# A convolution fed by a transform: first and last steps in orders of their own, a shared transform, and batch norm values ahead of a barrier

### Which function is being tuned?

```python
def reference(x, g_pos, g_neg, bias, input_factor, output_factor, W, V, gamma, beta):
    # quantised 3x3 convolution with a cubic input, three weight sets, added to x
    v = dac(ln_over_channels(x) * input_factor)          # round(clip(., -1, 1) * 127) / 127 * 0.6
    v = jnp.pad(jnp.swapaxes(v, -2, -1), 1 pixel on each side)
    patches = unfold2d(v, 3, 3, 1, 1)
    fv = patches + 0.1 * patches ** 3
    g = g_pos - g_neg
    outs = [jnp.einsum('bctfyx,ocyx->btfo', fv, g[i]) for i in range(3)]
    mem = adc(outs[2]) + 4 * adc(outs[0]) + 2 * adc(outs[1])   # adc: round to 1/256, clip to +-16
    x = x + transpose(mem * output_factor + bias)
    # tokens: layer norm, times W, batch norm, then a recurrence over the 4096 tokens of an image
    t = to_tokens(x)
    Wx = einsum('bti,hi->bth', ln(t), W)
    Wx = (Wx - mean(Wx)) * rsqrt(var(Wx) + 1e-5) * gamma + beta     # over all images and tokens
    y_t = sigmoid(Wx_t + y_{t-1} @ V.T)
    return from_tokens(t + y)
```

### What was edited?

The guards for units outside 0 to 31 go, and with them the calls of `step` ahead of and behind the loop. In their place every engine has its own written list of what it does before the loop and after it, over a hundred calls for most engines. The loop starts at unit 4 instead of 5 and still covers 20 units; the order inside `step` changes too, on all five queues. For units 0 and 1 the transform is split: GpSimd makes the row differences and two pairs of components, ScalarE the multiples by 3, 2 and 4, VectorE the third pair. GpSimd also takes the three differences of the weights from VectorE. TensorE no longer waits for all twelve weight halves: each component waits for its own. Batch norm's scale and shift are computed at the end of phase 1, ahead of the barrier, and V is loaded at the start. Loads of the first inputs are reordered. The arithmetic stays the same.

```diff
-        LOOP0, LOOPS, BEFORE, AFTER = 5, 5, 6, 5
-        def run(eng, step):
-            for n in range(-BEFORE, LOOP0):
-                step(Unit(n))
+        LOOP0, LOOPS = 4, 5
+        def loop(eng, step):
             with eng.Fori(0, LOOPS) as i:
                 for n in range(LOOP0, LOOP0 + 4):
                     step(Unit(n, i))
-            for n in range(LOOP0 + 4 * LOOPS, UNITS + AFTER):
-                step(Unit(n))
...
# GpSimd, units 0 and 1 (transform() stays for the others)
+            def rows_apart(u, h):
+                nc.gpsimd.tensor_tensor(D[:, 0:n], wide[:, row + 2 * K:row + 2 * K + n], wide[:, row:row + n], ALU.subtract)
+            def pair_34(u, h):
+                nc.gpsimd.tensor_tensor(F[:, 3, 0:n], dd[:, :, 2 * K:3 * K], quads(o2, h, 1), ALU.add)
+                nc.gpsimd.tensor_tensor(F[:, 4, 0:n], dd[:, :, 2 * K:3 * K], quads(o2, h, 1), ALU.subtract)
+            def pair_05(u, h):
+                nc.gpsimd.tensor_tensor(F[:, 0:6:5, 0:n]..., dd[:, :, 2 * K:4 * K]..., quads(D4, h, 2)..., ALU.subtract)
-            for u in first_units:
-                for h in range(2):
-                    transform(u, h)
-                    for pair in ("12", "34", "05"):
-                        low(u, h, pair)
+            difference(0)
+            rows_apart(Unit(0), 0)
+            difference(1)
+            difference(2)
+            pair_34(Unit(0), 0)
+            pair_05(Unit(0), 0)
+            low(Unit(0), 0, "34")
...
# ScalarE, units 0 and 1
+            def thirds(u, h):
+                nc.scalar.activation(quads(T3, h, 2), inner_rows, ACT.Copy, scale=3.0)
+            def doubles(u, h):
+                nc.scalar.activation(quads(o2, h, 1), rows_of(D, h, 4, slice(K, 2 * K)), ACT.Copy, scale=2.0)
+            def fourfolds(u, h):
+                nc.scalar.activation(quads(D4, h, 2), rows_of(D, h, 4, slice(0, 2 * K)), ACT.Copy, scale=4.0)
...
# VectorE, units 0 and 1
+            def inner_rows(u, h):
+                nc.vector.tensor_tensor(quads(PQ, h, 2), dd[:, :, K:3 * K], quads(T3, h, 2), ALU.subtract)
+            def pair_12(u, h):
+                nc.vector.tensor_tensor(F[:, 1, 0:n], pq[:, :, K:2 * K], pq[:, :, 0:K], ALU.add)
+                nc.vector.tensor_tensor(F[:, 2, 0:n], pq[:, :, K:2 * K], pq[:, :, 0:K], ALU.subtract)
...
# TensorE
+            def weights_ready(u, k, c):
+                if u.is_(0) and k == 0:
+                    pe.wait_ge(s["weights_high"], HIGH_ORDER.index(c) + 1)
+                    pe.wait_ge(s["weights_low"], HIGH_ORDER.index(c) + 1)
-            transpose_q(a, 0)
-            transpose_q(a, 1)
+            transpose_q(Unit(0), 0)
             centre_w()
-            transpose_q(b, 0)
-            transpose_q(b, 1)
-            pe.wait_ge(s["weights_high"], COMPS)
-            pe.wait_ge(s["weights_low"], COMPS)
-            pe.wait_ge(s["wct_ready"], 1)
+            transpose_q(Unit(0), 1)
+            transpose_q(Unit(1), 0)
+            transpose_q(Unit(1), 1)
+            transpose_q(Unit(2), 0)
+            m1(Unit(0), 0)
+            m1(Unit(0), 1)
+            m3(Unit(0), 0)
+            m3(Unit(0), 1)
...
# VectorE, end of phase 1 (the same lines go from phase 2); ScalarE: Sqrt and the Sigmoid's table
+            nc.vector.memset(affine.eps[:, :], EPS_BN)
+            dve.wait_ge(s["bn_ready"], 2 * SLABS)
+            nc.vector.bn_aggr(mean_var[:, :], bn_sums[:, :, :].rearrange("p n s -> p (n s)")).then_inc(affine.params, 1)
...
+            nc.vector.tensor_tensor(shift[:, :], beta_col[:, :], shift[:, :], ALU.subtract).then_inc(affine.affine_ready, 1)
```

More of the change, by code:

```diff
@@ L125, in phase1 @@
         x_buf = carve(2 * SLAB).rearrange("c (s n) -> c s n", s=2)
+        raw_end = taken[0]
+        copies = carve(4 * TILE)
+        m1s, m3s, S_s, d = [copies[:, n * TILE:(n + 1) * TILE] for n in range(4)]
         wn = carve(2 * 4 * CH).rearrange("c (t k n) -> c t k n", t=2, k=4)
@@ L339, in step @@
                 store_t(U.at(-1), 0)
-                store_t(U.at(-1), 1)
-            for n in range(-BEFORE, UNITS + AFTER):
+                store_wx(U.at(-2), 0)
+                next_x_tok(U.at(5), 0)
+            for n in range(LOOP0, LOOP0 + 4 * LOOPS):
                 step(Unit(n))
+            store_t(Unit(22), 1)
+            store_wx(Unit(21), 1)
+            store_t(Unit(23), 0)
+            store_t(Unit(23), 1)
+            next_x_tok(Unit(28), 1)
+            store_wx(Unit(22), 0)
+            store_wx(Unit(22), 1)
+            next_x_tok(Unit(29), 0)
+            store_t(Unit(24), 0)
+            store_wx(Unit(23), 0)
+            store_t(Unit(24), 1)
+            next_x_tok(Unit(29), 1)
+            next_x_tok(Unit(30), 0)
+            store_wx(Unit(23), 1)
+            store_t(Unit(25), 0)
+            store_t(Unit(25), 1)
+            store_wx(Unit(24), 0)
+            next_x_tok(Unit(30), 1)
+            store_wx(Unit(24), 1)
+            store_t(Unit(26), 0)
+            store_t(Unit(26), 1)
+            store_wx(Unit(25), 0)
+            store_wx(Unit(25), 1)
+            store_t(Unit(27), 0)
+            store_t(Unit(27), 1)
+            store_wx(Unit(26), 0)
+            store_wx(Unit(26), 1)
+            store_t(Unit(28), 0)
+            store_t(Unit(28), 1)
+            store_wx(Unit(27), 0)
+            store_t(Unit(29), 0)
+            store_wx(Unit(27), 1)
+            store_wx(Unit(28), 0)
+            store_t(Unit(29), 1)
+            store_wx(Unit(28), 1)
+            store_t(Unit(30), 0)
+            store_t(Unit(30), 1)
+            store_wx(Unit(29), 0)
+            store_wx(Unit(29), 1)
+            store_t(Unit(31), 0)
+            store_wx(Unit(30), 0)
+            store_t(Unit(31), 1)
+            store_wx(Unit(30), 1)
+            store_wx(Unit(31), 0)
+            store_wx(Unit(31), 1)
             for h in range(2):
@@ new lines, in _ @@
+            low(Unit(0), 1, "05")
+            low(Unit(1), 0, "34")
+            pair_05(Unit(1), 0)
+            rows_apart(Unit(1), 1)
+            low(Unit(1), 0, "12")
+            low(Unit(1), 0, "05")
+            pair_34(Unit(1), 1)
+            pair_05(Unit(1), 1)
+            low(Unit(1), 1, "34")
+            low(Unit(1), 1, "12")
+            low(Unit(1), 1, "05")
+            transform(Unit(2), 0)
+            low(Unit(2), 0, "34")
+            low(Unit(2), 0, "12")
+            low(Unit(2), 0, "05")
@@ new lines, in _ @@
+            transform(Unit(2), 1)
+            low(Unit(2), 1, "12")
+            low(Unit(2), 1, "34")
+            low(Unit(2), 1, "05")
+            transform(Unit(3), 0)
+            residual(Unit(0), 0)
+            residual(Unit(0), 1)
+            low(Unit(3), 0, "34")
+            low(Unit(3), 0, "12")
+            low(Unit(3), 0, "05")
+            transform(Unit(3), 1)
+            low(Unit(3), 1, "12")
+            low(Unit(3), 1, "34")
+            low(Unit(3), 1, "05")
+            transform(Unit(4), 0)
@@ new lines, in _ @@
+            residual(Unit(1), 0)
+            low(Unit(4), 0, "05")
+            low(Unit(4), 0, "34")
+            low(Unit(4), 0, "12")
+            transform(Unit(4), 1)
+            residual(Unit(1), 1)
+            low(Unit(4), 1, "34")
+            low(Unit(4), 1, "12")
+            low(Unit(4), 1, "05")
+            transform(Unit(5), 0)
+            low(Unit(5), 0, "12")
+            low(Unit(5), 0, "05")
+            low(Unit(5), 0, "34")
+            transform(Unit(5), 1)
+            residual(Unit(2), 0)
@@ L440, in step @@
-                residual(U.at(-1), 1)
                 low(U.at(2), 1, "05")
-                low(U.at(2), 1, "12")
                 transform(U.at(3), 0)
-            run(pool, step)
+            loop(pool, step)
+            residual(Unit(22), 1)
+            low(Unit(26), 0, "34")
+            low(Unit(26), 0, "12")
+            low(Unit(26), 0, "05")
+            transform(Unit(26), 1)
+            residual(Unit(23), 0)
+            residual(Unit(23), 1)
+            low(Unit(26), 1, "12")
@@ new lines, in _ @@
+            low(Unit(26), 1, "05")
+            low(Unit(26), 1, "34")
+            transform(Unit(27), 0)
+            low(Unit(27), 0, "34")
+            low(Unit(27), 0, "12")
+            low(Unit(27), 0, "05")
+            transform(Unit(27), 1)
+            residual(Unit(24), 0)
+            low(Unit(27), 1, "34")
+            low(Unit(27), 1, "05")
+            low(Unit(27), 1, "12")
+            residual(Unit(24), 1)
+            transform(Unit(28), 0)
+            low(Unit(28), 0, "34")
@@ new lines, in _ @@
+            low(Unit(28), 0, "12")
+            low(Unit(28), 0, "05")
+            transform(Unit(28), 1)
+            residual(Unit(25), 0)
+            residual(Unit(25), 1)
+            low(Unit(28), 1, "34")
+            low(Unit(28), 1, "12")
+            low(Unit(28), 1, "05")
+            transform(Unit(29), 0)
+            low(Unit(29), 0, "34")
+            low(Unit(29), 0, "12")
+            low(Unit(29), 0, "05")
```

(229 more changed lines are left out.)

2451 lines of the change are left out of this document (1992 added, 459 removed).

### Where does the old version spend its time?

How to read it: one execution, slowest core, us unless ns; L and a number is a source line. 1 busy time by engine, 2 the same in 40 slices (tenths; PEclk the granted TensorE clock), 3 DMA queues, 4 the chain that set the end, 5 groups by cost and what they waited for, 6 DMA issues and landing times. The chain is left out here.

```text
span 1845.3 us, 31985 instructions
## 1 busy us (share of the span) xinstructions
PE 1619.0 (88%) x8898; PEld 960.3 (52%) x8898; DVE 1349.5 (73%) x4015; ACT 1257.3 (68%) x2826; POOL 1376.7 (75%) x947
## 2 busy tenths in 40 slices
PE   0006999999999999999999999999999997499984
PEld 0002455555555555555555555555555554488874
DVE  5535778888778878878878888888766555388874
ACT  3334677777777777777777777777766545399974
POOL 4745998888888888888888888888888312048657
PEclk9999999999999999999999999999999998599987
DMA  3011223322222232223333223332222223879998
GB/s 135 34 34 34 67 72 98 102 99 92 92 94 92 100 96 94 96 100 97 106 108 104 93 93 94 102 103 92 81 69 69 81 69 103 307 322 415 422 415 341
DMA packets 94981, 240.68 MB, mean 130 GB/s; under 512 B 5712, under 2 KB 72016, under 8 KB 88400
## 3 DMA queue, kind: packets, MB, share of 16 engines
q1 hardware_dynamic: 94800, 238.57, 36.1%
HBM read 137.89 MB, written 100.66 MB: 129 GB/s over the span
## 5 line engine op out<-in xcount | busy, mean ns | idle before, releaser
L1016 PE MATMUL bank<-arena,Uh 128*128 128x512 f16 x1728 | 551.7, 385 | 3.3 <-issue 1.3
L1016 PE MATMUL bank<-arena,Ul 128*128 128x512 f16 x864 | 332.3, 385 | 0.0
L1016 PE MATMUL bank<-H,Uh 128*128 128x512 f16 x864 | 331.3, 383 | 0.0
L1016 PE MATMUL bank<-L,Uh 128*128 128x512 f16 x864 | 331.3, 383 | 0.0
L1016 PE MATMUL bank<-H,Ul 128*128 128x512 f16 x864 | 331.3, 383 | 0.0
L1016 PEld LDWEIGHTS bank<-arena,Uh 128*128 128x128 f16 x1728 | 169.6, 98 | 199.5 <-issue 5.6
L420 POOL TENSOR_TENSOR arena<-arena 128x1024 f32<-128x1024 f32 x64 | 151.0, 2360 | 142.2 <-ACT arena L545 142.2
L831 DVE BATCH_NORM_STATS2 st_t<-bank 128x6 f32<-128x128 f32 x512 | 113.7, 284 | 181.5 <-PE bank L986 181.5
L1300 POOL TENSOR_TENSOR arena<-arena,y_w 128x2048 f32<-128x2048 f32 x32 | 145.1, 4549 | 126.7 <-ACT y_w L1321 120.8
L471 ACT ACTIVATE arena<-arena,nm_x,rk_x 128x128 int16<-128x128 f32 x512 | 204.1, 481 | 45.9 <-DVE arena L744 39.0
L1430 PE MATMUL zp<-y_w,vt 128*128 128x128 f32 x1152 | 202.3, 325 | 37.0 <-ACT y_w L1321 18.3
(11 more groups left out here) (109 smaller groups left out, 3393.5 us busy)
## 6 DMA issues: line engine op xcount, KB each, us to landing
arena<-in_x_tok SPq DMA_DIRECT2D x64, 512.0 KB, 3.3
arena<-in_x SPq DMA_DIRECT2D x64, 512.0 KB, 4.7
t_scratch<-arena SPq DMA_DIRECT2D x64, 512.0 KB, 3.3
wx_scratch<-arena SPq DMA_DIRECT2D x64, 512.0 KB, 2.9
arena<-t_scratch SPq DMA_DIRECT2D x16, 2048.0 KB, 14.9
out<-arena SPq DMA_DIRECT2D x16, 2048.0 KB, 18.2
wx_w<-wx_scratch SPq DMA_DIRECT2D x6, 2048.0 KB, 18.4
arena<-wx_scratch SPq DMA_DIRECT2D x6, 2048.0 KB, 14.7
```

The source lines that it names most:

```text
L1016: ins = nc.tensor.matmul(by_k(bank[u.pair(k)][:, :]), weights[:, c, g, tap, :], data, start=first and n == 0, stop=n == 3 * TAPS - 1, skip ...
```

### What were the times without the change?

| what | value |
| --- | --- |
| median of three runs | 1845.59 us (1844.54 to 1845.93) |
| the profiled execution's own time | 1847.15 us |
| its span in the trace | 1845.3 us |
| TensorE matmuls busy | 1619.0 us (88%) |
| GpSimd busy | 1376.7 us (75%) |
| VectorE busy | 1349.5 us (73%) |
| ScalarE busy | 1257.3 us (68%) |
| mean DMA rate | 130 GB/s; 307 to 422 GB/s in the last six fortieths of the span |

### What happened to the run time?

Faster: a run takes 3.4% less time than it did.

The changed kernel takes 1783.47 us (median of 4 runs, 1780.96 to 1785.13); the kernel before took 1845.76 us beside it (1844.54 to 1846.09). The ratio is 0.9663, with a 95% interval of [0.9646, 0.9679]: 62.3 us less. The profiled execution of the changed kernel has a span of 1782.9 us and a time of its own of 1785.13 us.

A forecast was written before the change was run, and what follows sets the result against it. The prediction took the convolution as bound by gap-free TensorE, with gains only at the two ends where it stands still. It summed 59 (net front) + 3 + 4 - 3 = 63 us, to 1783 us, range 1764 to 1806 us.

The forecast's parts named there:

- The main cause: Front, before the convolution: first matmul at about 85 to 90 us instead of 154.73 us, 67 us gained.
- what the early start gives back: Convolution: about 8 us return as stalls in units 0 to 3, and 3 us are set against the new loop.
- the tail: End of phase 1: the new order removes little of a serial chain of transposes; 4 us gained.
- the batch norm values: Barrier: the 3.56 us aggregate and what hangs on it hide under the last store's wait; about 3 us gained.
- The danger that the prediction named: Loop: new order leaves TensorE waiting 4 us in each of 20 units, giving 1863 us; slower had chance 0.03.

### Why the total was right although two of its terms were not

**The main cause, as predicted: the convolution begins 67.4 us earlier.** The prediction put the first convolution matmul at 85 to 90 us, for 67 us gained, by splitting the transform over three engines and by letting the convolution start ahead of transposes that belong to later units. It runs at 87.30 us instead of 154.73. Both reasons were tested. With units 0 and 1 transformed on GpSimd alone the first matmul came 15.1 us later and the kernel took 1816.09 us, 32.6 more than the changed one; with the split kept but two transposes of units 2 and 3 and all the weights ahead of the convolution again, it came 24.0 us later and the kernel took 1804.37 us, 20.9 more; with both undone, 40.0 us later and 1834.08 us, 50.6 of the 62.3 us that were gained. At the barrier between the phases the two parts cost 25.8 and 21.6 us, and together 47.7: they add.

Not all of that price is the front's. In both runs without the split TensorE was idle for over 14 us between 300 and 1400 us, instead of 6.6, behind stops of VectorE at one place of four turns of the loop, long after units 0 and 1. Why VectorE stops there is open. If these 7.5 us are taken off, the split is worth about 18 us at the barrier, and the two parts together about 40; that is an estimate.

**27.5 us of the early start come from neither part.** The kernel with both parts undone still began to convolve at 127.27 us, 27.5 us ahead of the kernel before. The traces suggest where those 27.5 us come from. Before, the tokens of units 2 and 3 were loaded one after another from 116.05 us on, and VectorE waited for each; it is VectorE's timeline of the kernel before:

```profile
119.42 1.64 DVE L714 BATCH_NORM_STATS2 st_x<-arena 128x6 f32<-128x128 f32 x8 [6.07 <-DMA arena<-in_x_tok]
...
128.42 1.64 DVE L714 BATCH_NORM_STATS2 st_x<-arena 128x6 f32<-128x128 f32 x8 [6.52 <-DMA arena<-in_x_tok]
...
138.59 1.65 DVE L714 BATCH_NORM_STATS2 st_x<-arena 128x6 f32<-128x128 f32 x8 [6.14 <-DMA arena<-in_x_tok]
...
151.02 1.65 DVE L714 BATCH_NORM_STATS2 st_x<-arena 128x6 f32<-128x128 f32 x8 [6.62 <-DMA arena<-in_x_tok]
```

The changed kernel issues loads of tokens from 19.7 to 81.2 us, and the one with both parts undone from 18.8 to 89.9 us. This reading is argued from the traces; no run put these loads back alone. The kernel with both parts undone finished its convolution only 1.5 us ahead of the kernel before. That does not make the 27.5 us worthless: it lost 26.0 us on the way, 18.4 as the changed kernel does (next point) and 7.6 to the waits behind VectorE in the loop.

**The term that was too small: what the early start gives back.** The prediction set 8 us of stalls in units 0 to 3 and 3 us for the new loop against the gain. From the first convolution matmul to the last, the changed kernel needs 1408.9 us instead of 1390.5: 18.4 us back. Of them 10.8 are new idle time of TensorE, near the 11 that the prediction allowed, in both places that it named: idle time grew from 4.66 to 11.01 us in the first 145 us and from 1.33 to 6.59 us in the 1100 us from 300 us on. Most of the stalls are waits for results of VectorE and ScalarE, and 2.8 us have no releaser in the profile, as the waits of TensorE from 80 to 1560 us show (us in total, times, longest):

```profile
PE bank L2441 <- DVE arena L1530: 36.1, 1, 36.1
...
PE bank L2486 <- DVE bank L1573: 4.9, 3, 3.4
PE bank L2486 <- ACT arena L765: 3.3, 3, 1.5
PE bank L2486 <- DVE bank L1608: 3.1, 2, 2.3
...
PE bank L2486 <- issue: 2.8, 4, 0.9
```

The first of them is the front itself. What was left out were 7.6 us of longer busy time: sixteen transposing matmuls that used to lie ahead of the convolution now lie inside it, sixteen matmuls of the tail lie there too, and the first 145 us run at a granted clock of 0.98 instead of 1.00. How the 7.6 us divide between these was not measured. No run put the loop's old order back either, so that it brought the stalls of the 1100 us is argued.

**The other term that was too small: the tail.** The prediction held it to be a serial chain of transposes that an order hardly shortens, and took 4 us. From the last convolution matmul to the barrier the time fell from 55.7 to 43.4 us. With the old order put back behind the loop alone this stretch was 53.8 us long again and the kernel took 1792.88 us, 9.4 more than the changed one. The chain was serial, but it began late, and more of it than needed stood at the end. Before, the last unit's residual reached TensorE 14.4 us after the last convolution matmul (1545.23 to 1559.67), now 6.7 us after it (1496.16 to 1502.87); the first line is TensorE's before, the second after:

```profile
1559.67 1.09 PE L986 MATMUL bank<-ident,arena 128*128 128x128 f32 x4 [2.38 <-issue]
```

```profile
1502.87 0.63 PE L2458 MATMUL bank<-ident,arena 128*128 128x128 f32 x4
```

From there to the end of ScalarE's last copy it took 27.8 us before and 22.9 now. So that copy ends 29.6 us behind the last convolution matmul instead of 42.2. The last piece, from that copy to the barrier, stayed as it was, 13.9 us against 13.5. The last store is still issued behind prefetches, at 1525.77 us against 1522.82, and the DMA engines are 93% busy until the barrier; that the store waits for them is argued, and no run moved it.

**Right: the batch norm values.** The prediction said that they would hide under the wait for the last store, worth 3 us. The aggregate now runs at 1526.50 us, 13 us ahead of the barrier, and the first matmul that depends on the values comes 3.55 us behind the barrier instead of 6.4; what it waits for now is the load of its window. When VectorE was held up behind the barrier by 2.9 us with nothing else changed, the kernel took 1786.06 us, 2.6 more. With the values put back behind the barrier it took 1793.03 us, 9.6 more, but VectorE then also stood still for 21.9 us in the second phase's loop, of which the cause is open; only about 3 of the 9.6 us can be put down to the values. From the barrier to the end the two traces differ by 1.05 us, so not even those 3 us need arrive whole.

**How it came out right.** Predicted: -67 + 11 - 4 - 3 = -63 us. In the traces: -67.4 + 18.4 - 12.3 - 1.05 = -62.4 us. The 7 us that were missing in what is given back and the 8 us that were missing in the tail cancelled. That the total came out within 1 us is luck; that the front carries it is not. The danger that the prediction named, a loop whose new order leaves TensorE waiting 4 us in each of 20 units, did not come: TensorE has 6.6 us of idle time in the 1100 us from 300 us on.

### What carries over to other kernels?

Where one engine is busy without a gap in the middle, the time is at the two ends, but a gain there is counted at the end of the busy stretch and not at its beginning: here 18.4 of 67.4 us were given back on the way, 10.8 as stalls and 7.6 as longer busy time. List what stands ahead of the first instruction of the bounding engine in its own queue and ask of each whether that instruction needs it; here two transposes of later units, with what prepares them on VectorE and ScalarE, were worth about 21 us. When a part is undone to learn its price, look in the trace at the stretches that it should leave alone: here 7.5 us of a price lay there. A tail that looks like a serial chain still has a beginning, and the order of the queues decides when it begins.

### What did the runs show of the hardware that was not expected?

**GpSimd and VectorE slow each other when both read SBUF twice.** In the kernel before, the same add of GpSimd takes 1.76 us beside products of VectorE and 0.65 us when VectorE is idle. Timelines of GpSimd and VectorE before:

```profile
85.04 1.76 POOL L389 TENSOR_TENSOR arena<-arena 128x224 f32<-128x224 f32 x1
...
148.91 0.65 POOL L389 TENSOR_TENSOR arena<-arena 128x224 f32<-128x224 f32 x1
```

```profile
83.13 10.54 DVE L702 SCALAR_TENSOR_TENSOR Ul<-arena,g_scale,Uh 128x1152 f16<-128x1152 f32 x6
```

The six products of VectorE take 10.54 / 6 = 1.76 us each on average, just the time of the slowed add. The Trainium skill, in "SBUF — State Buffer", section "SBUF: two separate sides", says that a VectorE operation with two SBUF inputs and a GpSimd operation that reads SBUF take turns on a shared pair of ports, each for a whole instruction; this trace agrees that each slows the other, with 1.76 against 0.65 us. Whole turns are not shown: in the changed kernel such a product took 1.39 us at 89.16 us, with GpSimd idle, and 1.39 + 0.65 us are more than 1.76. The changed kernel pays for the sharing too while both engines work on the transform: VectorE's subtraction of 128x1152 takes 3.64 us at 72.19 us, and the same one took 1.35 us at 55.45 us in the kernel before, where GpSimd had nothing to do.

**A reduction over the partitions costs much more than its record.** The record of it is 0.39 us long, but GpSimd stands still around it for 6.53 + 7.20 us on nothing that the profile shows. GpSimd's timeline of the changed kernel:

```profile
54.52 0.39 POOL L456 PARTITION_ALL_REDUCE gall<-gmax  x1 [6.53 <-issue]
62.10 2.06 POOL L465 TENSOR_TENSOR arena<-arena 128x896 f32<-128x896 f32 x1 [7.20 <-issue]
```

Before it was 5.79 + 7.04 us, of which up to 1.6 us may be a wait for VectorE, whose own reductions ended 1.6 us into it. In both kernels this lies in the front: now ahead of the transform of unit 1, before ahead of that of unit 0's second half.

**VectorE can stand still at a loop's turn.** With the batch norm values behind the barrier it stood for 11.01 us ahead of 1626.06 us, while DMA was 98% busy at 413 GB/s; the chain of work that ended last has this as two pieces of 6.01 and 4.91 us, each right behind an instruction of the loop's own line. In the convolution's loop the stops are shorter, 2.0 to 2.8 us each, with DMA 29% busy on average. The Trainium skill, in "Runtime: NRT & Kernel Launch", section "Instruction fetch mechanics", says that a taken branch to a page of instructions that is no longer at hand must fetch it by DMA before the engine goes on; the place and the busy DMA fit that, but no run here shows the fetch, and why only some of the kernels have such waits stays open.
